# Wider candidate segments in the second step, and logits tiles set between the matmuls of two products

**Profile.** One profiled execution on the slowest core, in us unless ns is written; L12 is line 12 of the kernel. 1 busy time (PEld: TensorE's weight loads), 2 busy tenths in 40 slices (PEclk: granted clock), 3 DMA queues, 4 the chain that ended last, 5 costly groups with the idle time before them and its releaser, 6 DMA issues.

```text
span 1113.1 us, 13028 instructions
## 1 busy us (share of the span) xinstructions
PE 971.5 (87%) x3847; PEld 647.6 (58%) x3847; DVE 929.5 (84%) x3097; ACT 652.6 (59%) x1356; POOL 142.1 (13%) x157
## 2 busy tenths in 40 slices
PE   2899999953999999999979968999968996999993
PEld 1777785633666766667656633446545563556662
DVE  4799995598888898989899039989999999999988
ACT  3556886272677686868752337329494766749210
POOL 0000001010121111211111000311110100121215
PEclk9899999985999999999989978999989998999996
DMA  9303321220111202101100001211201110110122
GB/s 317 144 2 150 151 77 75 77 76 0 39 39 39 76 1 76 39 39 39 39 29 10 1 1 38 76 38 39 76 1 38 39 39 1 38 41 37 39 85 76
DMA packets 14858, 62.16 MB, mean 56 GB/s; under 512 B 1984, under 2 KB 8384, under 8 KB 8384
## 3 DMA queue, kind: packets, MB, share of 16 engines
q1 hardware_dynamic: 14784, 61.30, 15.0%
HBM read 57.10 MB, written 4.19 MB: 55 GB/s over the span
## 4 chain that ended last, share of the span: by engine, by line
PE 42%; DVE 36%; ACT 16%; issue 4%; SPq 1%; DMA 1%; DVEq 0%; ACTq 0%
PE banks L966 24%; PE banks L1079 7%; DVE mbuf L1316 5%; DVE arena L1402 5%; ACT lifted L735 3%; ACT lifted L732 3%; DVE nmax L1288 3%; PE banks L985 3%; PE banks L999 3%; DVE arena L1193 3%; DVE mbuf L1396 3%; ACT arena L559 3%; PE banks L956 3%; DVE arena L1531 2%; DVE arena L1197 2%
## 5 line engine op out<-in xcount | busy, mean ns | idle before, releaser
L966 PE MATMUL banks<-arena 128*128 128x256 f32 (+1 forms) x1024 | 349.3, 492 | 8.9 <-ACT arena L559 8.9
L966 PEld LDWEIGHTS banks<-arena 128*128 128x128 f32 x1024 | 190.6, 192 | 126.0 <-issue 112.1
L966 PE MATMUL banks<-Xn,arena 128*128 128x256 f32 (+1 forms) x1024 | 240.9, 383 | 0.7 <-ACT arena L559 0.7
L966 PEld LDWEIGHTS banks<-Xn,arena 128*128 128x128 f32 x1024 | 189.3, 191 | 38.8 <-issue 14.5
L559 ACT ACTIVATE arena<-banks 128x512 f32<-128x512 f32 (+3 forms) x206 | 104.8, 529 | 139.4 <-PE banks L985 88.9
L544 POOL TENSOR_TENSOR Xb<-Xb,arena 128x256 f32<-128x256 f32 x96 | 98.7, 1029 | 598.1 <-ACT arena L559 506.1
L1288 DVE TENSOR_REDUCE nmax<-banks 128x1 f32<-128x2048 f32 x32 | 73.0, 2281 | 87.0 <-PE banks L999 87.0
L1402 DVE MAX8 arena<-mbuf 128x8 f32<-128x64 f32 x1024 | 136.0, 210 | 2.2
L822 ACT ACTIVATE arena<-banks,nmax 128x2048 f32<-128x2048 f32 x32 | 62.9, 1966 | 121.0 <-DVE nmax L1288 121.0
L1316 DVE SCALAR_TENSOR_TENSOR mbuf<-arena,th 128x2048 uint8<-128x2048 f32 x56 | 132.8, 2408 | 0.9
L1016 PE MATMUL banks<-arena 128*128 128x257 f32 x512 | 116.7, 388 | 9.7 <-DVE arena L1197 9.7
(11 more groups left out here) (180 smaller groups left out, 1009.9 us busy)
## 6 DMA issues: line engine op xcount, KB each, us to landing
arena<-in_adj SPq DMA_DIRECT2D x48, 1024.0 KB, 4.8
Xb<-in_x SPq DMA_DIRECT2D x4, 512.0 KB, 8.2
x_scratch<-Xb SPq DMA_DIRECT2D x1, 2048.0 KB, 6.3
arena<-x_scratch SPq DMA_DIRECT2D x1, 2048.0 KB, 9.5
out<-Xb SPq DMA_DIRECT2D x2, 896.0 KB, 4.1
U12s<-in_L_gnn_U SPq DMA_DIRECT2D x4, 256.0 KB, 10.2
U3s<-in_L_gnn_U SPq DMA_DIRECT2D x2, 256.0 KB, 9.3
arena<-in_L_gnn_W SPq DMA_DIRECT2D x1, 256.0 KB, 2.7
```

The source lines that it names most:

```text
L966: last = nc.tensor.matmul(pr[:, n % 2, 0:width], panel[:, j * P:(j + 1) * P], right[:, j, 0:width], start=j == 0, stop=j == NT - 1)
```

**Starting point.**

| | before |
|---|---|
| median of 3 runs | 1114.61 us (1114.42 to 1114.68) |
| the profiled execution | 1114.9 us, span 1113.1 us |
| granted TensorE clock, mean | 0.948 of full |
| TensorE busy | 971.5 us, 87% |
| VectorE busy | 929.5 us, 84% |
| ScalarE busy | 652.6 us, 59% |
| chain that ended last | PE 42%, DVE 36%, ACT 16%, issue 4% |

**Task.**

```python
def _adj_from_feats(Xa, W1, W2, W3):
    logits = (Xa @ W1) @ W2 @ (Xa @ W3).T / TAU          # 2048 x 2048
    idx = jnp.argsort(-logits, axis=1)
    vals = jnp.take_along_axis(logits, idx, axis=1)
    csum = jnp.cumsum(jax.nn.softmax(vals, axis=1), axis=1)
    k_i = jnp.sum(csum < P_NUC, axis=1) + 1              # P_NUC = 0.9
    ...                                                  # keep the k_i greatest of each row
    return jax.nn.softmax(masked, axis=1)

for s in range(2):
    A = _adj_from_feats(Xa, W1, W2, W3)
    Xf = Rf @ Xf
    Xb = Rb @ Xb
    Xa = A @ Xa
    Z = Z + (Xf @ U1[s] + Xb @ U2[s] + Xa @ U3[s])
# then x + layernorm(X + Z) * gamma + beta
```

**Patch.** In step two (index 1) a segment is 128 values wide in place of 64, so a row has 16 segments and 128 candidates in place of 32 and 256. All operations over candidates read the shorter stretch in step two. Step one keeps its sizes. Also in step two the order after the first logits tile changes: before, tiles 0 to 3 of the logits stand ahead of the four "second" products. After, tile 1 is issued behind matmul j = 5 and tile 2 behind j = 12 of the first product, and tile 3 behind j = 8 of the second one. Each j is one chunk of 128 of the sum over 2048.

```diff
-SEG = 64
-NSEG = N // SEG
-NC = 8 * NSEG
+SEG = (64, 128)
+NSEG = (N // SEG[0], N // SEG[1])
+NC = (8 * NSEG[0], 8 * NSEG[1])
...
-FIRST_BETWEEN = ((1, 1, 3, 0), (0, 0, 0, 4))
+FIRST_BETWEEN = ((1, 1, 3, 0), (0, 0, 1, 3))
+LOGITS_INSIDE = ({5: 1, 12: 2}, {8: 3})
...
+GUESTS = {(1, "second", n): at for n, at in enumerate(LOGITS_INSIDE)}
...
         def product(n, panel, right, width, step, task):
...
+                    if j in GUESTS.get((step,) + task, {}):
+                        logits(step, GUESTS[(step,) + task][j])
...
-                    if kind == "logits" and not (inside and t >= SLOTS):
+                    guest = step and kind == "logits" and 0 < t < SLOTS
+                    if kind == "logits" and not guest and not (inside and t >= SLOTS):
                         logits(step, t)
...
                     if kind == "fine":
-                        c = cand[:, i % 2, :]
+                        c = cand[:, i % 2, 0:n_cand]
...
-                            for j in range(NSEG // 2):
-                                first = (side * NSEG // 2 + j) * 8
+                            for j in range(nseg // 2):
+                                first = (side * nseg // 2 + j) * 8
                                 collected = done.on(nc.vector.max(out=cand[:, i % 2, first:first + 8],
-                                                                  in_=mbuf[:, j * SEG:(j + 1) * SEG]))
+                                                                  in_=mbuf[:, j * SEG[step]:(j + 1) * SEG[step]]))
...
                     if kind == "finish":
-                            c = cand[:, t % 2, :]
+                            c = cand[:, t % 2, 0:n_cand]
```

More of the change, by code:

```diff
@@ L343, in build @@
         nat = view(2 * D).rearrange("p (s n) -> p s n", s=2)
-        cand = view(2 * NC).rearrange("p (s n) -> p s n", s=2)
+        cand = view(2 * NC[0]).rearrange("p (s n) -> p s n", s=2)
         E = view(SLOTS * N).rearrange("p (s n) -> p s n", s=SLOTS)
@@ L362, in build @@
         junk = mbuf[:].bitcast(mybir.dt.uint8).rearrange("p (s n) -> p s n", s=2)
-        junk2 = ctx.enter_context(nc.sbuf_tensor("junk2", [P, 2, NC], mybir.dt.uint8))
+        junk2 = ctx.enter_context(nc.sbuf_tensor("junk2", [P, 2, NC[0]], mybir.dt.uint8))
         banks = ctx.enter_context(nc.psum_tensor("banks", [P, 8, BANK], f32))
@@ L1279, in _ @@
             for step in range(2):
-                coarse = COARSE[step]
+                coarse, nseg, n_cand = COARSE[step], NSEG[step], NC[step]
                 probed, compared, factored, moved = {}, {}, {}, {}
@@ L1319, in _ @@
                     if kind == "fine":
-                        c = cand[:, i % 2, :]
+                        c = cand[:, i % 2, 0:n_cand]
                         dve.wait_ge(vec_done, max(moved[i // 2], junk2_free[i % 2]))
                         probed[i // 2] = junk2_free[i % 2] = done.on(nc.vector.scalar_tensor_tensor(
-                            out=junk2[:, i % 2, :], in0=c, scalar=th[:, i:i + 1], in1=c, op0=ALU.is_gt, op1=ALU.mult,
+                            out=junk2[:, i % 2, 0:n_cand], in0=c, scalar=th[:, i:i + 1], in1=c, op0=ALU.is_gt, op1=ALU.mult,
                             accum_out=Ms[:, i:i + 1]))
@@ L1412, in _ @@
                         link(nc.vector.reduce_max(
-                            eighth[:, two], cand.rearrange("p s (g e) -> p s g e", e=8)[:, :, :, 7],
+                            eighth[:, two], cand[:, :, 0:n_cand].rearrange("p s (g e) -> p s g e", e=8)[:, :, :, 7],
                             axis=AX))
@@ L1435, in _ @@
                         for t in (2 * i, 2 * i + 1):
-                            c = cand[:, t % 2, :]
+                            c = cand[:, t % 2, 0:n_cand]
                             dve.wait_ge(vec_done, junk2_free[t % 2])
                             junk2_free[t % 2] = done.on(nc.vector.scalar_tensor_tensor(
-                                out=junk2[:, t % 2, :], in0=c, scalar=hi[:, t:t + 1], in1=c, op0=ALU.is_gt,
+                                out=junk2[:, t % 2, 0:n_cand], in0=c, scalar=hi[:, t:t + 1], in1=c, op0=ALU.is_gt,
                                 op1=ALU.mult, accum_out=Ms[:, t:t + 1]))
                         for t in (2 * i, 2 * i + 1):
-                            c = cand[:, t % 2, :]
+                            c = cand[:, t % 2, 0:n_cand]
                             dve.wait_ge(vec_done, junk2_free[t % 2])
@@ L1447, in _ @@
                             dve.wait_ge(vec_done, masked - 1 + t % 2)
-                            tops = done.on(nc.vector.max(out=top8[:, t % 2, 8:16], in_=cand[:, t % 2, :]))
+                            tops = done.on(nc.vector.max(out=top8[:, t % 2, 8:16], in_=cand[:, t % 2, 0:n_cand]))
                         done.on(nc.vector.tensor_tensor(out=Ts[:, two], in0=Ts[:, two], in1=Ms[:, two],
@@ L1475, in _ @@
                         for t in (2 * i, 2 * i + 1):
-                            c = cand[:, t % 2, :]
+                            c = cand[:, t % 2, 0:n_cand]
                             junk2_free[t % 2] = done.on(nc.vector.scalar_tensor_tensor(
-                                out=junk2[:, t % 2, :], in0=c, scalar=cut[:, t:t + 1], in1=c, op0=ALU.is_ge,
+                                out=junk2[:, t % 2, 0:n_cand], in0=c, scalar=cut[:, t:t + 1], in1=c, op0=ALU.is_ge,
                                 op1=ALU.mult, accum_out=Ms[:, t:t + 1]))
```

**Estimate beforehand.** VectorE was taken to set step two's pace, with TensorE close behind: last "keep" ends at 1077 + 3 - 34 = 1046 us, plus 36 behind it and about 2 of stalls, some 1085 us, range 1075 to 1098.

**Effect.** The edit saved 1.5% of the run time.

The kernel took 1097.6 us (median of 4 runs, 1096.63 to 1097.8) against 1114.64 us (1114.42 to 1114.79) before: 17.0 us less, a ratio of 0.9847 with a 95% interval of 0.9832 to 0.9862. The forecast was 1085 us, with a range of 1075 to 1098. No row was bisected over its whole width: VectorE's instructions fell from 3097 to 2841, by exactly the 16 x 16 greatest-of-eight operations that the wider segments save.

A forecast was written before the change was run, and what follows sets the result against it.

The forecast's parts named there:

- VectorE's saving: Step two's candidate work: 1.1 us less per tile from wider segments, 1.05 from shorter candidate operations; 4.3 us per pair, 34 in all.
- The search starts later: Start of step two: logits tile 1 comes about 3 us later behind six chunks, so VectorE's search starts 3 us later.
- without today's 25 us of idle time: TensorE's own work after the first kept rows, without those waits, would end near 1045 us, about where VectorE's search ends.
- some 19 us of early idle time: Between step two's first logits tiles: the interleaving fills some 19 us of TensorE's early idle time.
- The wait of up to 9 us for the first kept rows: Early in step two: TensorE, its early idle time filled, will instead wait up to 9 us for the first kept rows.
- All of it is on the path: Step two's pairs: all of VectorE's 34 us saving counts as long as VectorE sets the pace.
- Behind the last "keep": End of the kernel: 36 us follow the last "keep", which finishes at 1046 us, giving a span of 1082 us.
- 2 us for stalls: Stalls between VectorE and TensorE, now of nearly equal load, add about 2 us to the span.
- The strongest way to end slower: A step two row has more than 8 values that matter in one 128-segment; its pair is bisected over whole rows: about 1185 us.

**Why the gain was 17 us and not 30.**

**The cause of the gain.** VectorE's shorter work on the candidates in step two. With the wider segments alone the kernel took 1101.1 us (ratio 0.988, 0.9863 to 0.9896), with the interleaving alone 1115.2 us (ratio 1.001, 1.0 to 1.0019), with both 1097.6. The interleaving brings nothing by itself and some 3.5 us on top of the segments. In the profile the whole net gain lies between the first and the last "keep" of step two, 24.1 us less over seven pairs of tiles, of which 7 us were given back ahead of and behind them. From the first probe to the last "keep" the stretch shrank from 412.9 to 385.0 us, 28.0 less, and VectorE's busy time in step two fell by the same 28.0 us, from 421.0 to 393.0.

**VectorE's saving: right for the operations that were changed, 6 us too large for the engine.** Forecast was 4.3 us per pair, 34 in all. Eight greatest-of-128 operations take 1.66 us where sixteen of 64 took 2.14; a pair has four such groups, so 1.9 us less. Two candidate operations take 0.64 us in place of 0.91; a pair has eight such twos, so 2.2 us less. Together this is 4.1 us per pair, 33 over eight. The Trainium skill, in "VectorE: DVE Perf Modes", section on the TRN2 errata, gives a VectorE instruction from SBUF to SBUF a fixed cost and, without a faster mode, one cycle per value beyond it (58 + FD cycles at 0.96 GHz), which would be 0.127 and 0.194 us for 64 and 128 values, an estimate. The trace agrees within 7%, with 0.134 and 0.207 from start to start; a single one lasts 0.210 and 0.278 us.

But VectorE's busy time fell by 28.0 us only, as some instructions that the change leaves as they are took longer, 4 to 5 us over the step. The clearest of them, before and after, in the groups of step two (busy us, mean ns):

```profile
L1416 DVE SCALAR_TENSOR_TENSOR eighth<-Ts,eighth 128x2 f32<-128x2 f32 x8 | 1.3, 160 | 0.3
```
```profile
L1421 DVE SCALAR_TENSOR_TENSOR eighth<-Ts,eighth 128x2 f32<-128x2 f32 x8 | 3.1, 384 | 0.3
```

The sixteen "keep" instructions took 39.8 us in place of 38.3. Why these became slower no run isolated.

**The search starts later: right in kind, too small in size.** The forecast let the search of step two start 3 us later, because six chunks of a 512-wide product now stand ahead of logits tile 1. Counted from the first logits tile, the first probe starts after 23.8 us where it was 17.9: 5.9 us later, not 3. The six chunks took 7.78 us in the kernel after, where the seven chunks behind them took 6.28:

```profile
649.27 7.78 PE L968 MATMUL banks<-arena 128*128 128x512 f32 x12
...
658.90 6.28 PE L968 MATMUL banks<-arena 128*128 128x512 f32 x14
```
```profile
648.00:654.00 6.00, 6.00 (x13) 3.42 (x14) 0.00 (x0) 1.57 (x4) 0.00 (x0) 0.50 0.00 0
```

The first fence has the timeline rows of these matmuls, two to a chunk, the second a window over most of the first twelve. The granted clock was 0.50 there, and full from 655 us on. At the pace of the fourteen behind, the twelve would have taken 5.4 us, so the lower clock cost 2.4 of the 2.9 us that the forecast missed here. The Trainium skill, in "TensorE: Matmul & The Clock Gate", Part 1, names the two levels, 1.2 and 2.4 GHz, and says that an engine that has been idle starts at the lower one. The trace agrees on both, in the kernel before: ahead of logits tile 3 TensorE stood idle for 9.07 us, the clock fell meanwhile, and the eight matmuls took 3.79 us at a granted clock of 0.50, where the same eight take 1.99 us at full clock.

```profile
671.70 3.79 PE L999 MATMUL banks<-arena 64*128 64x512 f32 x8 [9.07 <-ACT arena L822]
```

But the fall that made the six chunks slow came without such idle time; the last section shows this.

This delay is on the path: with the tiles behind chunks 0, 8 and 3 in place of 5, 12 and 8 the first probe started 4.2 us earlier and the kernel took 1093.9 us, 3.7 less.

**TensorE "without today's 25 us of idle time": this step failed.** The forecast let TensorE run from the first flipped rows to the last without waits, and so end with VectorE near 1046 us. Its work there was the same: from the first flip to the last it was busy for 324.2 us before and 324.8 after, as these windows show (the kernel before, then after).

```profile
734.00:1085.00 351.00, 324.24 (x1198) 196.61 (x1197) 324.59 (x1170) 215.66 (x438) 48.91 (x51) 0.97 0.11 40
```
```profile
724.00:1066.00 342.00, 324.79 (x1191) 196.32 (x1190) 310.32 (x960) 215.39 (x438) 59.14 (x51) 0.98 0.11 41
```

But of 26.8 us of waits 17.2 stayed (7.5 for kept rows, 9.7 for ScalarE's copies). Counted from the first logits tile, the first flip came 9.0 us earlier (81.0 us behind it in place of 90.0). The forecast took some 19 us of early idle time as filled. The kernel before shows 14.2 us of waits there, and 4.8 of them came back as a new one: the fourth product waited for its input from GpSimd, which waited for ScalarE to copy out the second, and ScalarE did that behind its search passes. The waits of the kernel before between the logits tiles, and the new one after:

```profile
PE banks L999 <- ACT arena L822: 14.2, 3, 9.1
```
```profile
706.18 17.78 PE L968 MATMUL banks<-arena 128*128 128x512 f32 x34 [4.81 <-POOL arena L518]
```

The wait of up to 9 us for the first kept rows, which the forecast expected, did not occur. From the first flip, at 723.8 us, TensorE would have come to the last one at 1049 us without waits; it came to it at 1066 us.

**"All of it is on the path": right over the seven pairs, with nothing to spare.** The forecast kept all of VectorE's saving on the path. Between the first and the last "keep" VectorE's busy time fell from 331.4 to 306.5 us, by 24.9, and the stretch by 24.1, from 356.1 to 332.0. VectorE's idle time in it rose by only 0.8 us. So what the pairs lack against the forecast's 30 us is mostly work that VectorE did not save, not new waiting.

A further saving would have met the other engines. When VectorE was relieved further (no last fine round, no read of the flag: 10.9 us less busy time and the 7.6 us of waits around the flag's read), the time fell by only 2.6 us, to 1095.0, and VectorE's wait for ScalarE's guess rose from 4.0 to 19.7 us. When TensorE was relieved (one of 16 chunks left out of each second product, 12.2 us less busy time), it fell by 3.3, to 1094.3. When ScalarE was relieved by 41.6 us as well as VectorE, it fell by 4.2 more, to 1090.8. So the path goes round: logits on TensorE, row maxima on VectorE, exponentials and search passes on ScalarE, then the next pair on VectorE and, behind the passes in ScalarE's queue, the copies for TensorE. Over the seven pairs of the kernel after TensorE is busy for 95% of the time, VectorE for 92% and ScalarE for 64%: ScalarE is not full, but its passes stand in the loop. That the loop is closed in this order is read from the traces; each link was not tested by itself.

**Behind the last "keep": +5 us.** The forecast took the 36 us behind it unchanged, and 2 us for stalls. Before, TensorE came to the flips of the last pair just as the last "keep" began (1074.9 and 1074.8 us). After, it still had products to do, and began these flips 5.1 us behind the start of the last "keep" (1056.6 and 1051.5 us):

```profile
1074.91 1.09 PE L985 MATMUL banks<-ident,arena 128*128 128x128 f32 x8
```
```profile
1056.59 1.04 PE L989 MATMUL banks<-ident,arena 128*128 128x128 f32 x8
```

The stretch from the last "keep" grew from 38.3 to 43.3 us. With less TensorE work these flips began 1.6 us behind the start of the last "keep", the stretch took 39.8 us, and the time fell almost only there, which shows that this end is TensorE's. By this reading it is here that the waits which TensorE kept cost time.

**The strongest way to end slower did not occur.** The forecast feared a row with more than 8 values that matter in one segment of 128, whose pair would then be bisected over whole rows. No segment raised the flag: VectorE's instructions fell by exactly the 256 that the wider segments save. That this holds for other inputs was not tried.

The sum in the forecast's terms: the search starts 5.9 us later where 3 were forecast; VectorE's work shrinks the stretch from the first probe to the last "keep" by 28.0 us where 34 were forecast; the end costs 5.0 us where 2 were forecast. These misses of 2.9, 6.0 and 3.0 us make 12 of the 13 us that were missing. The measured time lies just inside the upper edge of the range; the forecast named none of the three misses as what could bring it there.

What is left open: why VectorE's unchanged instructions took 4 to 5 us longer, and whether the loop would give more if ScalarE alone were relieved.

**What to carry to other kernels.**

Where one engine sets the pace and another is busy for some 95% of the same stretch, as TensorE is here, take a saving at full size only up to the idle time that this next engine can really lose; read that idle time by what ended it, and ask whether that releaser gets faster too. Compare the busy time of the whole engine before and after, and not only that of the instructions that were changed. A copy that stands behind long passes in an engine's queue passes that engine's load on to whoever waits for it. When work is moved in front of the first link of a long chain to fill a gap, the gap's gain has to be weighed against the start of the chain, and the moved work has to be priced at the clock that the rows show for that stretch.

**What the runs showed of the hardware.**

TensorE's clock fell to its lower level without idle time on TensorE. The kernel after runs 32 matmuls of 2 columns each in one piece ahead of the first product, from 644.72 us on (timeline row). The clock is full from 645 to 647 us and at 0.50 from 648 us on, as the window of 648 to 654 us above shows, with TensorE busy throughout.

```profile
644.72 4.70 PE L1043 MATMUL banks<-key_sums,arena 128*128 128x2 f32 x32
```
```profile
645.00:647.00 2.00, 2.00 (x20) 2.00 (x20) 2.00 (x1) 0.00 (x0) 0.00 (x0) 1.00 0.00 0
```

In the kernel before and in the six kernels of the experiments the clock also fell while these narrow matmuls ran, at points from about 646.5 to 649.6 us, with TensorE busy up to the fall. The 512-wide matmuls that follow, also without a gap, are the ones that took 7.78 us for twelve. The busy share alone did not tell this; the granted clock of the same rows did.
